# Experts on tiles of 128 rows, with raw weights in a ring and a quarter of the weight units unsplit

### Which function is being tuned?

```python
mla_out = ao @ o_w + o_b                                  # 1600 rows of 512
probs = softmax(mla_out @ router_w + router_b)            # E = 8 experts
topw, topi = top_k(probs, 2)                              # each row goes to 2 experts
topw = topw / (topw.sum(-1, keepdims=True) + 1e-08)
h1 = gelu(mla_out @ w1[e] + b1[e])                        # 512 -> 1024, float32
h2 = h1 @ w2[e] + b2[e]                                   # 1024 -> 512
moe_out = sum over e of combine[:, e] * h2[e]
return hs + 0.3 * moe_out
```

### What was edited?

A tile has 128 rows, and there are 32 tiles. The weights of two experts stand unsplit in a ring and are loaded once per expert. A tile uses 16 units of weights (128x512), in 8 pieces of two. Pieces 3 and 7 are multiplied unsplit in float32, with rows copied whole; the other six are split again for each tile, in one buffer. The rows are now held and the weights move in both layers, so the hidden layer comes out as rows by columns, needs its bias added by VectorE, and is transposed on TensorE (8 transposes a tile, beside 4 of the rows). The weighting moves to GpSimd. The biases are loaded per expert, as whole rows broadcast to all partitions. TensorE, ScalarE and VectorE read the slot of each tile's expert from the plan.

```diff
-TR = 256
+TR = P
+WHOLE = (3, 7)
@@ SyncE
+                def reload_raw(e, part, lows, uses):
+                    sp.wait_ge(low_done, lows)
+                    sp.wait_ge(used, uses)
+                    load_raw(e, part)
+                    sp.wait_ge(raw_loaded[part], (e + 1) * 16)
+                    sp.sem_inc(raw_ready[part], 1)
...
+                for e in range(2, E):
+                    freed = [expert_value(1 + i, e - 2, PIECES * (NT + 2)) for i in range(4)]
+                    before_outputs, outputs = outputs, expert_value(0, e - 2, NT)
+                    reload_raw(e, 0, freed[0], freed[1])
+                    if e > 2:
+                        reload_biases(e - 1, before_outputs)
+                    reload_raw(e, 1, freed[2], freed[3])
+                reload_biases(E - 1, outputs)
@@ GpSimd
+                pool.wait_ge(y_sb, t + 1)
+                pool.tensor_scalar(y_t[t % 2][:, :], y_t[t % 2][:, :], item_t[t % ITEMS][:, 0:1], None, ALU.mult)
...
+                if t > 0:
+                    pool.wait_ge(added, t * 16)
+                pool.indirect_dma_start(total[:, :], bass.IndirectOffsetOnAxis(ap=row_i[t % 2][:, :], axis=0),
+                                        y_t[t % 2][:, :], None, compute_op=ALU.add).then_inc(added, 16)
@@ ScalarE
+            def split_high(t, k, slot):
+                if t > 0:
+                    act.wait_ge(used, USED_NTH[t - 1, k])
+                act.activation(part_of(w1h, w2h, k), raw_of(slot, k), ACT.Copy).then_inc(high_done, 1)
...
+            for t in range(NT):
+                if t > 0:
+                    split_high(t, 6, slot_of(before_need))
+                if t + 3 < NT:
+                    load_rows(t + 3)
+                for h in range(2):
+                    high_hidden(t, h)
+                whole_hidden(t)
+                if t + 2 < NT:
+                    high_rows(t + 2)
+                    whole_rows(t + 2)
+                    following = need_of(act, t + 2)
+                if t + 1 < NT:
+                    gelu(t + 1, 0)
+                if t + 2 < NT:
+                    act.wait_ge(raw_ready[0], following)
+                    split_high(t + 2, 0, slot_of(following))
+                    split_high(t + 2, 1, slot_of(following))
+                if t + 1 < NT:
+                    gelu(t + 1, 1)
+                if t + 2 < NT:
+                    split_high(t + 2, 2, slot_of(following))
+                if t + 1 < NT:
+                    act.wait_ge(raw_ready[1], need)
+                    split_high(t + 1, 4, slot_of(need))
+                    split_high(t + 1, 5, slot_of(need))
+                before_need, need = need, following
@@ TensorE
+            def hidden(t, h, slot):
...
+                for c in range(KC):
+                    if c % 2 == 0:
+                        piece_ready(t, 2 * h + c // 2)
+                    if 2 * h + c // 2 in WHOLE:
+                        if c == 2:
+                            pe.wait_ge(xTw_done, t + 1)
+                        m = nc.tensor.matmul(bank[h][:, :], xTw[t % 2][:, c - 2, :], raw_unit(slot, 2 * c + h),
+                                             start=False, stop=(c == KC - 1))
+                        continue
+                    wh, wl = (w[:, c, h * HALF:(h + 1) * HALF] for w in (w1h, w1l))
+                    nc.tensor.matmul(bank[h][:, :], xTl[t % 2][:, c, :], wh, start=(c == 0), stop=False)
+                    nc.tensor.matmul(bank[h][:, :], xTh[t % 2][:, c, :], wl, start=False, stop=False)
+                    m = nc.tensor.matmul(bank[h][:, :], xTh[t % 2][:, c, :], wh, start=False, stop=(c == KC - 1))
+                    if c % 2 == 1:
+                        m.then_inc(used, 1)
...
+            for t in range(NT):
+                if t + 1 < NT:
+                    following = slot_of(need_of(pe, t + 1))
+                    hidden(t + 1, 0, following)
+                hidden_transposes(t)
+                if t + 2 < NT:
+                    rows_of(t + 2)
+                if t + 1 < NT:
+                    hidden(t + 1, 1, following)
+                result(t, slot)
+                slot = following
@@ VectorE
+            for t in range(NT):
+                if t > 0:
+                    output(t - 1, before_slot)
+                    split_low(t, 4, slot)
+                    split_low(t, 5, slot)
+                if t + 1 < NT:
+                    dve.wait_ge(biases_ready, need)
+                    add_bias(t + 1, 0, next_slot)
+                for h in range(2):
+                    low_hidden(t, h)
+                if t + 2 < NT:
+                    low_rows(t + 2)
+                    need = need_of(dve, t + 2)
+                if t > 0:
+                    split_low(t, 6, slot)
+                if t + 1 < NT:
+                    add_bias(t + 1, 1, next_slot)
+                before_slot, slot, next_slot = slot, next_slot, slot_of(need)
+                if t + 2 < NT:
+                    for k in (0, 1, 2):
+                        split_low(t + 2, k, next_slot)
+            output(NT - 1, before_slot)
```

More of the change, by code:

```diff
@@ L54 @@
 TOP = 2
-TR = 256
-TW = TR // P
+TR = P
 NT = (TOP * B * S + E * (TR - 1)) // TR
 NTE = -(-B * S // TR)
-W1_ORDER = (*range(0, FC, 2), *range(1, FC, 2))
+HALF = FF // 2
+UNITS = 2 * KC + FC
+PIECES = UNITS // 2
+WHOLE = (3, 7)
+XS = 4
+ITEMS = 6
 GROUPS = 4
@@ L100, in over_batches_from_four, with raw_units, nth, high_order @@
     step(B - 1, 1)
[L103 to L111, removed]
+def raw_units(k):
+    first = 4 * (k % 2) + k // 2 if k < KC else 2 * k
+    return first, first + (3 if k < KC else 2), 2 if k < KC else 1
+def nth(order):
+    return {k: i + 1 for i, k in enumerate(order)}
+def high_order():
+    order = [(0, k) for k in (0, 1, 2, 4, 5, 6)] + [(1, k) for k in (0, 1, 2)]
+    for t in range(NT):
+        order += [(t, 6)] if t > 0 else []
+        order += [k for k in ((t + 2, 0), (t + 2, 1), (t + 2, 2), (t + 1, 4), (t + 1, 5)) if k[0] < NT]
+    return order
+def low_order():
+    order = [(0, k) for k in (0, 1, 2, 4, 5, 6)] + [(1, k) for k in (0, 1, 2)]
+    for t in range(NT):
+        order += [(t, k) for k in (4, 5, 6) if t > 0] + [(t + 2, k) for k in (0, 1, 2) if t + 2 < NT]
+    return order
+def use_order():
+    order = [(0, k) for k in range(KC)]
+    for t in range(NT):
+        order += [(t + 1, k) for k in range(KC) if t + 1 < NT] + [(t, k) for k in range(KC, PIECES)]
+    return order
+HIGH_NTH, LOW_NTH = nth(high_order()), nth(low_order())
+USED_NTH = nth(use_order())
+PER_TILE = PIECES - len(WHOLE)
+def spare(table, k, each):
+    return max(table[t, k] - each * (t + 1) for t in range(NT - 3))
+FREED = ((spare(LOW_NTH, 2, PER_TILE), spare(USED_NTH, 3, PIECES)),
+         (spare(LOW_NTH, 6, PER_TILE), spare(USED_NTH, 7, PIECES)))
 def over_attend_steps(eng, step):
@@ L267, in build @@
         x_row_i = [place(f"x_row_i{i}_{k}", [S, 1], U32) for i in range(2) for k in range(TOP)]
-        v_b_b = place("v_b_b", [S, LAT])
         o_b_b = place("o_b_b", [S, D])
+        plan = [place(f"plan{i}", [P, E]) for i in range(7)]
+        region_w = cursor[0]
         assert cursor[0] <= region_s
-        cursor[0] = region_a
-        plan = [place(f"plan{i}", [P, E]) for i in range(3)]
+        raw = place("raw", [P, 2, UNITS, D])
+        assert cursor[0] <= region_s
+        cursor[0] = region_b + (3 * KC * LAT) * 4
+        w1h = place("w1h", [P, KC, FF], F32R)
+        w1l = place("w1l", [P, KC, FF], F32R)
+        w2h = place("w2h", [P, FC, D], F32R)
+        end = max(end, cursor[0])
+        cursor[0] = region_x
+        w2l = place("w2l", [P, FC, D], F32R)
+        b1_ring = place("b1_ring", [P, 2, FF])
+        b2_ring = place("b2_ring", [P, 2, D])
+        assert cursor[0] <= region_a
+        cursor[0] = region_a
+        xs = [place(f"xs{i}", [P, D]) for i in range(XS)]
+        xTh = [place(f"xTh{i}", [P, KC, P], F32R) for i in range(2)]
+        xTl = [place(f"xTl{i}", [P, KC, P], F32R) for i in range(2)]
+        h1 = [place(f"h1{i}", [P, FF]) for i in range(2)]
+        h1Th = place("h1Th", [P, FC, P], F32R)
+        xTw = [place(f"xTw{i}", [P, 2, P]) for i in range(2)]
+        h1Tw = place("h1Tw", [P, 2, P])
+        item_t = [place(f"item_t{i}", [P, 2]) for i in range(ITEMS)]
+        row_f = [place(f"row_f{i}", [P, 1]) for i in range(2)]
+        row_i = [place(f"row_i{i}", [P, 1], U32) for i in range(2)]
+        assert cursor[0] <= region_w
+        cursor[0] = region_s
+        h1Tl = place("h1Tl", [P, FC, P], F32R)
+        y_t = [place(f"y_t{i}", [P, D]) for i in range(2)]
         plan_c = place("plan_c", [P, E, NTE])
@@ L276, in build @@
         plan_t = place("plan_t", [P, NT, E])
[L277 to L295, removed]
+        plan_m = place("plan_m", [P, NT, E])
+        plan_n = [place(f"plan_n{i}", [P, NT]) for i in range(4)]
+        assert cursor[0] <= region_b + (3 * KC * LAT) * 4
         end = max(end, cursor[0])
@@ L425, in build @@
```

(306 more changed lines are left out.)

146 lines of the change are left out of this document (27 added, 119 removed).

### Where does the old version spend its time?

One profiled execution on the slowest core, in us unless ns is written; L12 is line 12 of the kernel. 1 busy time (PEld: TensorE's weight loads), 2 busy tenths in 40 slices (PEclk: granted clock), 3 DMA queues, 4 the chain that ended last, 5 costly groups with the idle time before them and its releaser, 6 DMA issues.

```text
span 1204.0 us, 21177 instructions
## 1 busy us (share of the span) xinstructions
PE 1096.7 (91%) x6788; PEld 901.0 (75%) x6788; DVE 855.0 (71%) x2006; ACT 580.1 (48%) x1292; POOL 263.2 (22%) x221
## 2 busy tenths in 40 slices
PE   3999999969999989999999829999999999999993
PEld 3666666636666668887877629989989999998992
DVE  3765555538999966766666558878888887888881
ACT  1344444445666534444444325645555564565560
POOL 1032000015666701222222221111111111111111
PEclk8999999988999999999999959999999999999997
DMA  7343333449990000110003277688688778878754
GB/s 211 103 134 134 98 98 98 149 59 355 380 356 0 0 12 15 29 27 27 19 22 99 75 224 250 208 252 250 209 257 240 235 220 243 252 208 263 234 135 126
DMA packets 124080, 189.77 MB, mean 158 GB/s; under 512 B 35032, under 2 KB 36284, under 8 KB 123976
## 3 DMA queue, kind: packets, MB, share of 16 engines
q1 hardware_dynamic: 113134, 169.27, 42.1%
q0 software_dynamic: 10496, 19.18, 8.5%
q10 hardware_dynamic: 410, 0.82, 0.2%
HBM read 137.02 MB, written 55.49 MB: 160 GB/s over the span
## 4 chain that ended last, share of the span: by engine, by line
PE 67%; DVE 12%; ACT 6%; DMA 5%; issue 5%; SPq 2%; POOL 1%; DVEq 1%; ACTq 0%; POOLq 0%
PE bank L1028 7%; PE bank L1221 6%; PE bank L1223 6%; PE bank L1222 6%; PE bank L1237 6%; PE bank L1239 6%; PE bank L1238 6%; DMA ctx<-in_ctx_dram 5%; PE bank L1113 4%; DVE Wel L1425 3%; PE bank L1187 3%; PE bank L1081 2%; PE bank L1090 2%; PE bank L1129 2%; ACT att L860 2%
## 5 line engine op out<-in xcount | busy, mean ns | idle before, releaser
L1221 PE MATMUL bank<-mTh,w1l 128*128 128x256 f32 x640 | 182.3, 285 | 4.7 <-DVE w1l L1624 4.7
L1223 PE MATMUL bank<-mTh,w1h 128*128 128x256 f32 x640 | 182.2, 285 | 0.0
L1222 PE MATMUL bank<-mTl,w1h 128*128 128x256 f32 x640 | 182.2, 285 | 0.0
L733 POOL DMA_INDIRECT total<-y_t,row_i x40 | 66.3, 1658 | 419.9 <-DVE y_t L1651 390.5
L930 ACT ACTIVATE w2h<-raw 128x512 fp32r<-128x512 f32 x160 | 99.7, 623 | 109.8 <-PE bank L1239 108.1
L706 POOL TENSOR_TENSOR We<-We,W_hc 128x512 f32<-128x512 f32 x64 | 100.1, 1596 | 214.4 <-ACT We L820 214.4
L1221 PEld LDWEIGHTS bank<-mTh,w1l 128*128 128x128 f32 x640 | 124.0, 194 | 5.8 <-issue 5.1
L1237 PE MATMUL bank<-w2h,h1l 128*128 128x512 f32 x320 | 126.4, 395 | 0.0
L1239 PE MATMUL bank<-w2h,h1h 128*128 128x512 f32 x320 | 124.7, 390 | 0.0
L1222 PEld LDWEIGHTS bank<-mTl,w1h 128*128 128x128 f32 x640 | 124.0, 194 | 0.7
L1238 PE MATMUL bank<-w2l,h1h 128*128 128x512 f32 x320 | 124.5, 389 | 0.0
(11 more groups left out here) (206 smaller groups left out, 2334.8 us busy)
## 6 DMA issues: line engine op xcount, KB each, us to landing
raw<-in_L_ffn_w_dram SPq DMA_DIRECT2D x40, 1024.0 KB, 8.1
raw<-in_L_ffn_w_dram SPq DMA_DIRECT2D x20, 2048.0 KB, 9.1
lists<-zeros SPq DMA_DIRECT2D x12, 2560.0 KB, 21.3
ctx<-in_ctx_dram SPq DMA_DIRECT2D x16, 768.0 KB
xs<-lists SPq DMA_DIRECT2D x20, 512.0 KB, 8.0
ctx<-in_ctx_dram SPq DMA_DIRECT2D x16, 512.0 KB
b_t<-in_L_ffn_b_dram SPq DMA_DIRECT2D x20, 256.0 KB, 8.1
total<-x_all SPq DMA_DIRECT2D x1, 3200.0 KB
```

What stands on the lines that cost most here:

```text
L1221: nc.tensor.matmul(bank[f % 2][:, 0:TR], wl, mTh[p][:, c, :], start=(c == 0), stop=False)
L1222: nc.tensor.matmul(bank[f % 2][:, 0:TR], wh, mTl[p][:, c, :], start=False, stop=False)
L1223: m = nc.tensor.matmul(bank[f % 2][:, 0:TR], wh, mTh[p][:, c, :], start=False, stop=(c == KC - 1))
```

### What were the times without the change?

| | |
|---|---|
| time, median of 3 runs | 1206.15 us (1201.63 to 1206.44) |
| the profiled execution | 1205.7 us, span 1204.0 us |
| busy: TensorE, VectorE, ScalarE, GpSimd | 1096.7, 855.0, 580.1, 263.2 us |
| 800 to 900 us: TensorE, VectorE, ScalarE | 100.0, 83.6, 59.2 us busy |
| 800 to 900 us: DMA | 231 GB/s, 0.76 of the engines' time |
| granted TensorE clock, mean | 0.969 of full speed |

### What was predicted before the run?

The prediction took TensorE to bound the expert stage. From 1206 us it took 59 for tiles, added 13 for handoffs and 10 for biases, took 4 at the end: 1166, taken as 1164 us, range 1140 to 1192.

### Faster or slower?

Run time went up by 4.0%.

The kernel takes 1256.03 us (median, 1247.11 to 1261.13) where the kernel before takes 1206.3 us: a ratio of 1.0404, 95% interval 1.0357 to 1.0452. It is 4% slower; 1164 us was forecast. Two of the four runs, at a mean granted clock of 0.94, took 1247 and 1252 us, and two at 0.89 took 1260 and 1261 us; the profiled run is of the first kind (1251.6 us, span 1249.9 us).

The account below looks back on a forecast made before the run.

Parts of the forecast that it names:

- reach the first tile of five experts late: an estimated 2 us each, 10 us: Changes of expert: biases reloaded behind the next weights in SyncE's queue come late at five experts, adding 10 us.
- 12.7 us of work: Expert stage, TensorE per 128-row tile: 8.2 us split, 3.2 us unsplit, 1.3 us transposes; 407 us for 32, 59 less.
- 0.4 us of handoffs: Expert stage, each tile: TensorE reads the slot of the weights from memory, an estimated 0.4 us, 13 us in all.
- VectorE and ScalarE did keep up: Expert stage, each tile: VectorE needs some 11.5 us and ScalarE at most 11.2 us, so both fit, barely.
- The rival named in the prediction: Expert stage: waits between engines raise a tile to 15 us, 480 us for 32, 1216 us total; slower had chance 0.08.
- The end: After the last result: one addition to the sum instead of two, 4.76 us less; weighting on GpSimd about 1 us more.

### Why was the prediction wrong?

**The main cause.** The change is slower because the biases of an expert are loaded too late. SyncE waits in one order for the second half of the expert's weights, for the first half of the next expert's, and then loads the biases. VectorE waits for them at the first tile of five experts, 10.3 to 23.2 us each and 88.3 us in all. Behind this wait in VectorE's order stands work that TensorE needs, and TensorE stands idle for 75.1 us. With the biases never reloaded (six experts then add the biases of the first two) the kernel took 1175.6 us in place of 1256.0; with them loaded ahead of the second half of the weights, and every expert's own biases kept, 1188.2 us; with them moved up by one transfer 1207.9 us. Before the whole change it was 1206 us. The same tiles are thus 1.4% faster than the kernel before in one order of three transfers and 4% slower in another.

**The step that failed** is the term "reach the first tile of five experts late: an estimated 2 us each, 10 us". The place, the cause and the number of waits were right, and the size was wrong by more than seven times: 75.1 us of idle TensorE. The prediction put the biases "behind the next weights" and gave no numbers for the 2 us. After an expert of only one tile SyncE waits for three landings in a row, 25.4 us, and a tile lasts 13.1 us: 12.6 us for the second half of the weights (738.29 to 750.92), 8.1 us for the next first half (to 758.99) and 4.7 us for the biases (to 763.73). Three of the five waits are of this kind, 21.5 to 23.2 us; the two behind experts of 6 and 10 tiles, where one landing stands ahead, are 10.3 and 10.9 us. How many rows an expert gets is the router's choice: each of 1600 rows goes to two of eight experts, which is 400 on average, some three tiles, but here four of the first six experts have one tile each. The prediction has no term for that.

**The cost of standing still was left out.** After each of the five waits TensorE runs for some 3.5 to 6.1 us at a granted clock of 0.50, that is 1.2 of 2.4 GHz, with 0.43 us from one split multiplication to the next where it is 0.23 otherwise: 7 to 14 of them, 1.5 to 2.8 us lost each time and 11.6 us in all. The Trainium skill says in TensorE: Matmul & The Clock Gate, Part 1, that the lower clock is the default state and activity releases it; the trace agrees, with 0.50 behind 19.7 idle us and 1.00 through 104.7 us without a gap. Between the profiled runs of the change (1249.9 us) and of the kernel without reloads (1173.9 us) the idle waits of TensorE for biases and weights at the changes of expert fall from 75.1 to 9.9 us and the loss at the half clock behind them from 11.6 to 1.5 us: 75 of the 76 us between them.

**The rate of the tiles was right, in part by luck.** Forecast were 12.7 us of work and 0.4 us of handoffs for 128 rows, and 13.1 us was measured, against 23.3 us for 256 rows before. The 0.4 us are not handoffs, though: in the long stretch of one expert TensorE was busy for 104.70 of 104.70 us. The work itself is longer than forecast: four unsplit multiplications at 0.86 us and not 0.80 make 0.24 us, and the rest is small differences of the steps. That a term for handoffs, which did not come, made up for it is luck. VectorE and ScalarE did keep up. The rival named in the prediction, waits between the engines in every tile that bring it to 15 us, did not happen: the waits stand at the changes of expert.

**The end was wrong.** Forecast were 4 us less, since of two additions to the sum in a row one would go. From TensorE's last multiplication to the end of the span there were 18.9 us before (1185.07 to 1204.0) and there are 20.2 us after (1229.75 to 1249.9): 1.2 us more. The rows that the forecast went by show TensorE's step at 1179.18 as the last ahead of the additions; with it the first half of the last tile ends, at 1179.65. The first addition ran beside the second half's multiplications, so that there was next to nothing to gain; and the weighting on GpSimd took 1.56 us at the end where VectorE had taken 0.48 us.

**What the order of the biases does not explain.** Without any reload the kernel still took 1175.6 us, where the sum of the forecast without its bias term was 1156. Of the 20 us between, the trace of that run shows a stall for weights of 9.9 us with 1.5 us lost at the half clock behind it, 4.6 us at the last tile (3.0 us of waiting for a split by VectorE and 1.6 us at the half clock), 1.0 us of waits in the first two tiles, and 5.5 us of the end, which grew by 1.5 us instead of shrinking by 4. These are 22.5 us; the stage began 2.6 us earlier than in the kernel before, which leaves 20. This is read from the traces; none of these parts was changed alone.

### What carries over to other kernels?

When an engine's queue issues several transfers and waits for each to land, add up every landing that stands ahead of the small one that somebody needs first, and do it for the shortest unit of work the data can produce, not for the average. Here 768 KB behind up to 4 MB in such an order cost some 80 us, more than twice what the better tile had gained (1175.6 us without reloads, 1256.0 with them, 1206 before the change). Moving the load ahead by one transfer gave 48 us back, and ahead of its own expert's second half of the weights 68 us. A wait that recurs at five places and costs 15 us each does not show in a stretch in which the bound engine is fully busy, so read the waits of the whole stage by their longest, and not by the rate of a good stretch. And when two operations stand in a row on the chain of waits at the end, look whether the bound engine is still at work beside the first: then removing it gains nothing.

### What did the runs show of the hardware?

The weighting of a tile on GpSimd (128x512) took 3.44 us in all tiles but the last. The slowest and fastest of its 32 times (duration in ns: min, median, max; first and last start):

```profile
L785 POOL TENSOR_SCALAR y_t<-y_t,item_t x32: 1557/3440/3443, 739.1 to 1230.8; 128x512 f32<-128x512 f32 x32
```

One of these tiles, VectorE and GpSimd, and GpSimd in the last tile:

```profile
950.61 2.35 DVE L1779 TENSOR_TENSOR w2l<-raw,w2h 128x1024 fp32r<-128x1024 f32 x2
950.88 3.44 POOL L785 TENSOR_SCALAR y_t<-y_t,item_t 128x512 f32<-128x512 f32 x1 [7.33 <-DVE y_t L1812]
```

```profile
1230.77 1.56 POOL L785 TENSOR_SCALAR y_t<-y_t,item_t 128x512 f32<-128x512 f32 x1 [5.64 <-DVE y_t L1812]
```

The last one, at 1230.77 us, took 1.56 us; VectorE had nothing to do by then. In the tile shown VectorE runs two splits of 1.2 us, each with two inputs from SBUF, in the same stretch. The Trainium skill says in SBUF — State Buffer, SBUF: two separate sides, that such an operation and a GpSimd operation that reads SBUF exclude each other for the whole instruction. The trace fits it in size: GpSimd's operation is 1.9 us longer, and 2.1 us of VectorE's two splits lie beside it. No run here took the splits away, so that the cause is not shown. The longer time did not hold up a tile of the long stretch, where TensorE was busy throughout.
